# Three fp16 passes for the attended values of the second attention, and a normalization spread over two turns of the second mixture

## The chip, the core and the metric

The kernel runs on one core of a Trainium2 chip. Five engines work side by side, each through its own queue in order: TensorE (PE, with its weight loads as PEld), VectorE (DVE), ScalarE (ACT), GpSimd (POOL) and SyncE (SP), which only issues transfers here. They wait for one another through semaphores. The metric is the device time of one execution in microseconds, the median of several runs.

## What is computed

A small language model of two layers on 16 batch elements of 1024 tokens with 64 features: embedding with a convolution, softmax attention, a mixture of experts, and then the two stages that the change touches:

```python
# second attention (per batch element; xn is the RMS-scaled input)
uv = silu(xn @ W_uv + b_uv);  u, v, base = uv[:, :128], uv[:, 128:256], uv[:, 256:]
q = base * gamma[0] + beta[0];  k = base * gamma[1] + beta[1]
attn = square(relu(q @ k.T * 128 ** -0.5))           # 1024 x 1024, no softmax
h = h + (u * (attn @ v)) @ W_o + b_o
# second mixture: two experts and their weights are chosen for each batch element
y = w0 * expert_i0(x) + w1 * expert_i1(x)
h = h + layer_norm(y + x) * gamma + beta
```

## The kernel before

The residual `h` stays in SBUF for the whole program, 128 partitions by 128 tiles by 64 features, 8 tiles to a batch element. Stages follow each other with a barrier between them.

**Second attention, `emit_attention1`.** One turn of the loop (`turns`, `body`) is one batch element `b`; two turns make a loop body, so that buffers alternate by parity. Inside a turn, `m` runs over 8 tiles of 128 keys. TensorE writes the scores of tile `m` into one of two PSUM tiles `sps` as three fp16 passes a half (high by high, high by low, low by high, line 1384), and behind it attends to tile `m - 1`, an fp32 product of `v_sb` and `a_sb` added up in the PSUM tile `ops` over the turn (line 1395). Between the two, VectorE takes the relu and the scale from PSUM (line 1483) and ScalarE squares in place (line 1517). The next element is prepared in the same turn, behind tiles 1 to 4: TensorE transposes the scaled input `xn` into `pps` (1406), then makes base, u (1414) and v (1409) from `xT`, one after the other through the single PSUM tile `pps`, each emptied by ScalarE. VectorE writes q and k in full and in fp16 (1490, 1492), GpSimd subtracts to get their low parts (1360). GpSimd also stages `xn` (1353, three steps) and centres the previous element's result (1364). The previous element's gated output (1460) is projected at tile 5 (1423) and added to `h` at tile 6 (1464, 1466), where its mean and variance follow (1471 to 1477).

What sets the order is the code of each engine's `body`: every engine runs its instructions in the order written, and `take()` counts the semaphore values waited for. Scores of the next turn wait for both low parts (`qk_ready`).

**Second mixture, `emit_experts`.** One turn `i` is again a batch element: GpSimd gathers the two experts' weights for `i + 2` (1776), TensorE runs both experts for `i`, and VectorE finishes `i - 1`: adds (1889), takes and subtracts the mean (1891 to 1893), prepares the weights of `i + 1` (1897 to 1905), sums ScalarE's squares (1909), multiplies by gamma (1912), waits for GpSimd's power of -0.5 (1789), multiplies by it (1914) and adds beta (1915). GpSimd adds the result into `h` (1791) and prepares the next residual `base` (1795).

Of the kernel before, what the change touches and what calls it, by code (L numbers as in the profile page):

```python
# [124 lines left out]
def attention1_weights(ctx, nc, wuv, buv, gam, bet, wo, bo):  # L125
    w = Weights(ctx, nc, "a1")
    w.uv = w.tensor("wuv", [D + 1, 3 * S1], (lambda t: t[0:D, :], wuv), (lambda t: t[D:D + 1, :], buv.unsqueeze(0)))
# [1162 lines left out]

def emit_attention1(nc, h_sb, stats, ident, w):
    mean, var, r1, r2 = (stats[:, i, :] for i in range(4))
    with ExitStack() as ctx:
        sb = lambda name, shape, dt=F32: ctx.enter_context(nc.sbuf_tensor(name, shape, dt))
        w_sb, gb, wo_sb, bo_sb = w.uv, w.gb, w.wo, w.bo
        xn = sb("xn1", [P, TILES, D])
        xT = sb("xT1", [D + 1, T])
        base = sb("base", [P, T])
        u_sb, v_sb = ([sb(f"{n}1_{i}", [P, T]) for i in range(2)] for n in "uv")
# [4 lines left out]
        a_sb = [sb(f"a1_{i}", [P, T]) for i in range(2)]  # L1304
# [13 lines left out]
        base_done = s("base_done1")  # L1318
        split = s("split1")
        qk_ready = s("qk_ready1")  # L1320
# [3 lines left out]
        s_done = s("s_done1")  # L1324
        relu_done = s("relu_done1")
        a_ready = s("a_ready1")
        o_done = s("o_done1")
        gated_done = s("gated_done1", 1)
        chain = s("dve_chain1")
        pool_done = s("pool_done1")  # L1330
        block = ctx.enter_context(nc.Block())

        def turns(eng, body):
# [3 lines left out]
            with eng.Fori(0, (NB - 2) // 2) as i:  # L1337
                body(i * 2 + 1, 1, True, True, settle=False)
                body(i * 2 + 2, 0, True, True)
            body(NB - 1, 1, True, False)  # L1340

        @block.gpsimd
        def _(pool):
            xn_free.open(pool)

            def body(b, par, has_prev, has_next, settle=True):
                if has_next:
                    nxt = 0 if b is None else b + 1
                    pool.wait_ge(xn_free.sem, xn_free.take())
                    x = xn[:, :, :]  # L1350
                    for n, (src, stat, op) in enumerate(((batch(h_sb, nxt), mean, ALU.subtract), (x, r1, ALU.mult),
                                                         (x, r2, ALU.mult))):
                        ins = nc.gpsimd.tensor_tensor(x, src, wide(batch(stat, nxt), D), op)
                        if n < 2:
                            ins.then_inc(pool_done.sem, 1)
                            pool.wait_ge(pool_done.sem, pool_done.take())
                    ins.then_inc(xn_ready.sem, 1)
                    for i in range(2):
                        pool.wait_ge(split.sem, split.take())
                        nc.gpsimd.tensor_tensor(low[i][1 - par][:, :], full[i][:, :], high[i][1 - par][:, :],  # L1360
                                                ALU.subtract).then_inc(qk_ready.sem, 1)
                for at in ([b - 1] if has_prev else []) + ([b] if b is not None and not has_next else []):
                    pool.wait_ge(mean_done.sem, mean_done.take())
                    nc.gpsimd.tensor_tensor(centred[:, :, :], batch(h_sb, at), wide(batch(mean, at), D),
                                            ALU.subtract).then_inc(centred_done.sem, 1)
                if settle:
                    for q in (xn_free, pool_done, split, mean_done):
                        q.settle(pool)
# [3 lines left out]
        def _(pe):  # L1372
            p_free.open(pe)
            gated_done.open(pe)
            w.wait(pe)
# [12 lines left out]
            def attend(par, m):  # L1388
                pe.wait_ge(a_ready.sem, a_ready.take())
                if m == 0:  # L1390
                    pe.wait_ge(gated_done.sem, gated_done.take())
                    pe.wait_ge(p_free.sem, p_free.taken + 1)
# [7 lines left out]
            def operand(kind):  # L1400
# [3 lines left out]
                if kind == "xT":  # L1404
                    for t in range(TILES):
                        last = nc.tensor.transpose(pps[0:D, t * P:(t + 1) * P], xn[:, t, :], ident[:, :])
                elif kind == "v":
                    for t in range(TILES):
                        last = nc.tensor.matmul(pps[:, t * P:(t + 1) * P], xT[:, t * P:(t + 1) * P],
                                                w_sb[:, S1:2 * S1], start=True, stop=True)  # L1410
                else:
                    col = 0 if kind == "u" else 2 * S1
                    for j in range(2):
                        last = nc.tensor.matmul(pps[:, j * HALF:(j + 1) * HALF], w_sb[:, col:col + S1],
                                                xT[:, j * HALF:(j + 1) * HALF], start=True, stop=True)
                        if kind == "base" and j == 0:
                            last.then_inc(xn_free.sem, 1)
# [9 lines left out]
            def body(b, par, has_prev, has_next, settle=True):  # L1427
                for m in range(TILES):
                    if b is not None:
                        scores(par, m)  # L1430
                        if m:
                            attend(par, m - 1)
                        elif has_prev:
                            attend(1 - par, TILES - 1)
                    if has_next and 1 <= m <= 4:
                        operand(("xT", "base", "u", "v")[m - 1])
                    if m == 5 and has_prev:
                        project()
                if b is not None and not has_next:
# [548 lines left out]
```

## Time and profile before

| | us |
|---|---|
| median of 3 runs (3010.32 to 3012.48) | 3011.26 |
| the profiled execution, its own time | 3009.74 |
| its span in the profile | 3007.9 |
| second attention, 2250 to 2806 | 556 |
| second mixture with its routing, 2806 to 3008 | 202 |

Over the span TensorE is busy 89%, VectorE 71%, ScalarE 65%, GpSimd 39%; the mean granted clock of TensorE is 0.955 of full speed. A share of busy time is an average over stages with different limits, so it is read by stage. The ends of matmuls are modelled and they overlap; the distance from one start to the next tells what one costs. A duration that is longer than that of its like tells that the instruction was held up after it started.

### The profile page before, as it was taken

To read this page: it belongs to the slowest core of one execution; us is meant where nothing else is said; L and a number is where in the kernel's file an instruction comes from. 1 tells how busy PE (TensorE), PEld (TensorE's weight loads), DVE (VectorE), ACT (ScalarE), POOL (GpSimd) and SP (SyncE) were. 2 spreads that over 40 slices of the span, in tenths; PEclk is the share of its full clock that TensorE was granted. 3 is DMA by queue.
4 is the path that set the end of the run, shared out by engine and by line. 5 is a ranking of instruction groups with operands and counts; after the bars stand their busy time and mean duration, and the time that the engine had idled before them with its cause. 6 is when DMAs were issued, how large, how long until landed. Compare 5 with 4: busy or idle time off the path is not lost. (4 is left out here: it accounts for less than half of the span.)

```text
span 3007.9 us, 49452 instructions
## 1 busy us (share of the span) xinstructions
PE 2669.9 (89%) x18838; PEld 1056.3 (35%) x18838; DVE 2121.7 (71%) x2984; ACT 1962.6 (65%) x2875; POOL 1165.0 (39%) x1062
## 2 busy tenths in 40 slices
PE   6883999999999999999999589999979999999375
PEld 4441232322233232223332234444434445544221
DVE  3444989999998999899899755555544555555577
ACT  2233999999999999999999445655553344333253
POOL 5552443333244333323432244544532222221366
PEclk9995999999999999999999789999998999999697
DMA  7651211111111111111111022121210000000011
GB/s 200 176 162 29 50 44 34 49 42 40 37 49 46 32 47 42 42 34 49 49 32 40 1 65 78 57 85 57 71 43 1 0 0 0 0 0 0 11 53 49
DMA packets 87005, 142.49 MB, mean 47 GB/s; under 512 B 28257, under 2 KB 30498, under 8 KB 86946
## 3 DMA queue, kind: packets, MB, share of 16 engines
q1 hardware_dynamic: 75170, 99.74, 12.4%
q0 software_dynamic: 11776, 41.97, 4.8%
q8 instruction: 36, 0.59, 0.1%
q14 instruction: 23, 0.19, 0.0%
HBM read 78.19 MB, written 4.72 MB: 28 GB/s over the span
## 5 line engine op out<-in xcount | busy, mean ns | idle before, releaser
L750 DVE TENSOR_REDUCE nmax<-ring 128x1 f32<-128x1024 f32 x1024 | 1191.3, 1210 | 125.4 <-PE ring L676 122.5
L798 ACT ACTIVATE exps<-ring,nmax 128x1024 f32<-128x1024 f32 x1024 | 1141.0, 1115 | 112.1 <-DVE nmax L750 110.6
L676 PE MATMUL ring<-k_stack,q_stack 96*128 96x512 f16 x2048 | 624.5, 387 | 57.5 <-ACT exps L798 28.1
L690 PE MATMUL outT<-exps,vz 128*32 128x256 f32 x8192 | 640.7, 391 | 0.9 <-DVE gated L762 0.5
L832 POOL TENSOR_TENSOR vz<-v,rz 128x128 f32<-128x128 f32 x257 | 102.8, 400 | 893.3 <-DVE rz L757 829.8
L1087 ACT ACTIVATE hid<-hps,b 128x1024 f32<-128x1024 f32 x256 | 285.1, 1114 | 199.1 <-PE hps L1028 197.8
L690 PEld LDWEIGHTS outT<-exps,vz 128*32 128x32 f32 x8192 | 169.1, 108 | 418.5 <-issue 392.7
L1483 DVE TENSOR_SCALAR a<-sps 128x1024 f32<-128x1024 f32 x128 | 156.2, 1220 | 212.7 <-PE sps L1384 210.4
L1517 ACT ACTIVATE a<-a 128x1024 f32<-128x1024 f32 x128 | 135.3, 1057 | 254.8 <-DVE a L1483 254.8
L676 PEld LDWEIGHTS ring<-k_stack,q_stack 96*128 96x128 f16 x2048 | 122.7, 98 | 469.6 <-ACT exps L798 329.7
L1038 PE MATMUL yps<-hid,w 128*64 128x512 f32 x1024 | 267.0, 600 | 1.2 <-ACT hid L1087 1.2
L1395 PE MATMUL ops<-a,v 128*128 128x512 f32 x512 | 243.5, 598 | 10.4 <-ACT a L1517 9.8
L1144 POOL TENSOR_TENSOR acc<-acc,term 128x512 f32<-128x512 f32 x112 | 142.5, 1272 | 242.5 <-DVE term L1271 241.4
L1028 PE MATMUL hps<-xs,w1h 128*64 128x512 f16 x1024 | 198.3, 381 | 1.0 <-issue 0.9
L798 ACT ACTIVATION_READ_ACCUMULATOR exps<-ring,nmax 128x1 f32 x1024 | 198.2, 194 | 0.0
L1028 PE MATMUL hps<-xs,w1l 128*64 128x512 f16 x1024 | 198.1, 380 | 0.0
L1271 DVE SCALAR_TENSOR_TENSOR term<-yps,b,wb 128x512 f32<-128x512 f32 x112 | 84.0, 750 | 131.0 <-PE yps L1038 113.5
L247 POOL DMA_INDIRECT win<-in_table,idx x128 | 121.7, 951 | 85.9 <-PE psT L265 60.0
L1360 POOL TENSOR_TENSOR a_ql<-a_q,a_qh 128x1024 f16<-128x1024 f32 x16 | 42.1, 2630 | 282.8 <-DVE a_qh L1492 282.8
L265 PE MATMUL psT<-ident,win 128*128 128x128 f32 x640 | 95.0, 291 | 52.3 <-DVE winT L372 26.8
L844 POOL TENSOR_TENSOR split_lo<-split_in,split_hi 128x1024 f16<-128x1024 f32 x64 | 136.6, 2134 | 11.4 <-POOL split_hi L838 11.4
L372 DVE COPY winT<-psT 128x640 f32<-128x640 f32 x64 | 52.7, 823 | 124.1 <-PE psT L265 123.9
(247 smaller groups left out, 3539.5 us busy)
## 6 DMA issues: line engine op xcount, KB each, us to landing
wb<-m_spread SPq DMA_DIRECT2D x256, 128.0 KB, 3.0
q_stack<-split_hi SPq DMA_DIRECT2D x256, 64.0 KB, 2.0
k_stack<-split_hi SPq DMA_DIRECT2D x256, 64.0 KB, 2.0
q_stack<-split_lo SPq DMA_DIRECT2D x128, 64.0 KB, 2.0
k_stack<-split_lo SPq DMA_DIRECT2D x128, 64.0 KB, 2.0
out_h<-h SPq DMA_DIRECT2D x16, 256.0 KB
win<-in_table,idx POOLq DMA_INDIRECT x128, 3.9
n_stack<-split_hi SPq DMA_DIRECT2D x16, 128.0 KB, 2.2
```

The lines of the kernel that those rows point to most:

```text
L676: last = nc.tensor.matmul(tile[:, j * HALF:(j + 1) * HALF], q_st[e.group][:, e.head, e.tile * P:(e.tile + 1) * P], k_st[e.group][:, e.head ...
L690: last = nc.tensor.matmul(outT[h * DH:(h + 1) * DH, quarter], vz[:, e.n % EG, h * DH:(h + 1) * DH], e_sb[:, e.n % EG, h, quarter], start=f ...
L750: nc.vector.tensor_reduce(nmax[:, e.head:e.head + 1], ring[e.slot][:, :], axis=AX.X, op=ALU.max, negate=True).then_inc(max_done.sem, 1)
L798: nc.scalar.activation(e_sb[:, k, e.head, :], tile[:, :], ACT.Exp, bias=nmax[:, e.head:e.head + 1], scale=1.0, accum_out=zsum[:, k, e.head ...
L844: nc.gpsimd.tensor_tensor(lo[i][:, :], split_in[i][:, :], hi[i][:, :], ALU.subtract).then_inc(split_done.sem, 1)
L1028: last = nc.tensor.matmul(hps[ht % 2][half, cols], w1[:, ht, half], xs[par][:, cols], start=(n == 0), stop=(n == 1), skip_group_check=True)
L1038: last = nc.tensor.matmul(yps[expert % 2][half * D:(half + 1) * D, :], w2_sb[:, ht, :], hid[ht % 2][:, half * HALF:(half + 1) * HALF], sta ...
L1087: nc.scalar.activation(hid[ht % 2][:, :], hps[ht % 2][:, :], ACT.Gelu, bias=b1_sb[:, ht:ht + 1], scale=1.0 / WS).then_inc(gelu_done.sem, 1)
L1144: step(nc.gpsimd.tensor_tensor(acc[:, :], acc[:, :], term[e % 2][:, :], ALU.add))
L1395: last = nc.tensor.matmul(ops_[:, cols], v_sb[par][:, m * P:(m + 1) * P], a_sb[m % 2][:, cols], start=(m == 0), stop=(m == TILES - 1), ski ...
L1483: nc.vector.tensor_scalar(a_sb[m % 2][:, :], sps[m % 2][:, :], 0.0, S1 ** -0.5, ALU.max, ALU.mult).then_inc(relu_done.sem, 1)
L1517: nc.scalar.activation(a_sb[m % 2][:, :], a_sb[m % 2][:, :], ACT.Square).then_inc(a_ready.sem, 1)
```

## The change

Attention. The squared scores and v are each held as an fp16 high part and an fp16 low part, and attending becomes three fp16 passes a half in place of one fp32 product. ScalarE still squares in fp32 (`a_f`, ring of 4); GpSimd converts to the high part (`high_part`, `a_h`); VectorE subtracts to get the low part (`low_part`, `a_l`). TensorE attends three tiles behind the scores (`AHEAD = 3`) and gets a semaphore of its own for a free PSUM tile (`s_free`, which ScalarE raises once it has seen the relu). The writing of q and k in full and in fp16 moves from VectorE to ScalarE (`split_part`), spread over tiles 3, 4 and 6; v is written twice by ScalarE, and GpSimd makes its low part (`split_values`). The input is held as fp16 high and low parts side by side in one 128-column tile, so that its transpose is an fp16 matmul with an fp16 identity and the projections are two fp16 passes each, with weights scaled by WS and split once in advance; for v a third pass adds the bias. GpSimd stages the input of `b + 2` in five steps spread over tiles 0 to 3 and 5. The projection of the previous element moves from tile 5 to tile 3, its addition and mean from tile 6 to tiles 3 and 4, the squares and the variance into tiles 6 and 7.

```diff
 TensorE
+                pe.wait_ge(s_free.sem, s_free.take())
...
-                    last = nc.tensor.matmul(ops_[:, cols], v_sb[par][:, m * P:(m + 1) * P], a_sb[m % 2][:, cols],
-                                            start=(m == 0), stop=(m == TILES - 1), skip_group_check=True)
+                    for n, (v, a) in enumerate(((vh, a_h), (vl, a_h), (vh, a_l))):
+                        last = nc.tensor.matmul(ops_[:, cols], v, a[m % RINGA][:, cols], start=(m == 0 and n == 0),
+                                                stop=(m == TILES - 1 and n == 2), skip_group_check=True)
...
-                        last = nc.tensor.matmul(pps[:, j * HALF:(j + 1) * HALF], w_sb[:, col:col + S1],
-                                                xT[:, j * HALF:(j + 1) * HALF], start=True, stop=True)
+                        first = nc.tensor.matmul(pps[:, cols], uvh[:, col:col + S1], xs[:, cols], start=True, stop=False)
+                        last = nc.tensor.matmul(pps[:, cols], uvl[:, col:col + S1], xs[:, cols], start=False, stop=True)
 VectorE
+            def low_part(m):
+                r = m % RINGA
+                dve.wait_ge(ah_done.sem, ah_done.take())
+                nc.vector.tensor_tensor(a_l[r][:, :], a_f[r][:, :], a_h[r][:, :], ALU.subtract).then_inc(a_ready.sem, 1)
...
+                        if m >= 2 or has_prev:
+                            low_part((m - 2) % TILES)
 GpSimd
+            def high_part(m):
+                pool.wait_ge(af_done.sem, af_done.take())
+                nc.gpsimd.tensor_copy(a_h[m % RINGA][:, :], a_f[m % RINGA][:, :]).then_inc(ah_done.sem, 1)
 ScalarE
+                    elif m == 3:
+                        act.drain().then_inc(base_done.sem, 1)
+                        act.wait_ge(base_done.sem, base_done.take())
+                        split_part(0, high[0][nxt][:, :])
+                        split_part(0, full[0][:, :]).then_inc(split.sem, 1)
...
+                    elif m == 6:
+                        split_part(1, full[1][:, :]).then_inc(split.sem, 1)
+                        act.drain().then_inc(v_split.sem, 1)
```

Mixture. Variance, power, gamma, beta and the addition into `h` of element `i - 1` move from turn `i` to the next one (`prev2`), with a semaphore `z_free` that VectorE waits for before it writes `z` again; the store of the output moves with them, and one more turn stands at the end.

```diff
+                if prev2:
+                    dve.wait_ge(squared.sem, squared.take())
+                    link(nc.vector.reduce_sum(zv[par][:, :], sq[:, :, :], AX.X))
...
                 if prev:
                     zb, mb = z[nxt][:, :, :], zm[:, :]
+                    dve.wait_ge(z_free.sem, z_free.take())
```

GpSimd in one attention turn. Before, in the loop (`a_ql`, `a_kl` are the low parts of q and k, `xn` the staged input, `a_centred` the centred result):

```order
L1353 TENSOR_TENSOR xn<-h,stats 128x512
L1353 ISA [waits pool_done1]
L1353 TENSOR_TENSOR xn<-xn,stats 128x512
L1353 ISA [waits pool_done1]
L1353 TENSOR_TENSOR xn<-xn,stats 128x512
L1360 TENSOR_TENSOR a_ql<-a_q,a_qh 128x1024 [waits split1]
L1360 TENSOR_TENSOR a_kl<-a_k,a_kh 128x1024 [waits split1]
L1364 ISA [waits mean_done1]
```

And now, tiles 4 to 7 of a turn (`a_h<-a_f` is the conversion):

```order
L1390 CAST a_h<-a_f 128x1024 [waits af_done1,pool_done1]
L1394 TENSOR_TENSOR a_ql<-a_q,a_qh 128x1024 [waits split1]
L1390 CAST a_h<-a_f 128x1024 [waits af_done1]
L1385 TENSOR_TENSOR xn<-x_f,xn 128x8x64
L1404 ISA [waits pool_done1,mean_done1]
L1404 TENSOR_TENSOR a_centred<-h,stats 128x512
L1390 CAST a_h<-a_f 128x1024 [waits af_done1]
L1394 TENSOR_TENSOR a_kl<-a_k,a_kh 128x1024 [waits split1]
L1390 CAST a_h<-a_f 128x1024 [waits af_done1]
L1399 TENSOR_TENSOR v_l<-v_f,v_h 128x1024 [waits v_split1]
```

A conversion now stands ahead of every other piece of GpSimd's work, and the low part of k stands behind the centring.

VectorE in the same turn, before, tiles 3 to 6:

```order
L1483 TENSOR_SCALAR a_0<-sps 128x1024 [waits s_done1]
L1490 TENSOR_SCALAR a_q<-base,gb 128x1024 [waits base_done1]
L1492 TENSOR_SCALAR a_qh<-base,gb 128x1024
L1490 TENSOR_SCALAR a_k<-base,gb 128x1024
L1492 TENSOR_SCALAR a_kh<-base,gb 128x1024
L1483 TENSOR_SCALAR a_1<-sps 128x1024 [waits s_done1]
L1483 TENSOR_SCALAR a_0<-sps 128x1024 [waits s_done1]
L1464 TENSOR_TENSOR a_proj<-pps,bo 128x512 [waits proj_done1]
```

And now, tiles 2 to 4 (`a_l` is the low part of the squared scores):

```order
L1546 TENSOR_TENSOR a_l<-a_f,a_h 128x1024 [waits ah_done1]
L1576 TENSOR_SCALAR a_f<-sps 128x1024 [waits s_done1]
L1550 TENSOR_TENSOR a_gated<-ops,u_0 128x1024 [waits o_done1]
L1546 TENSOR_TENSOR a_l<-a_f,a_h 128x1024 [waits ah_done1]
L1576 TENSOR_SCALAR a_f<-sps 128x1024 [waits s_done1]
L1554 TENSOR_TENSOR a_proj<-pps,bo 128x512 [waits proj_done1]
L1557 ISA [waits dve_chain1]
L1557 TENSOR_TENSOR h<-h,a_proj 128x512
L1546 TENSOR_TENSOR a_l<-a_f,a_h 128x1024 [waits ah_done1]
L1576 TENSOR_SCALAR a_f<-sps 128x1024 [waits s_done1]
```

Each relu now has the subtraction for the tile two before it ahead of it on VectorE, and the four writes of q and k are gone from there.

## Rows read from the trace of the kernel before

**Rows 1.** Windows by stage: busy us of PE, PEld, DVE, ACT, POOL; clock; DMA.
```profile
2250.00:2806.00 556.00, 528.77 (x2048) 270.32 (x2048) 293.72 (x294) 211.64 (x211) 142.31 (x96) 0.97 0.00 0
...
2840.00:3008.00 168.00, 104.63 (x388) 35.83 (x388) 113.53 (x259) 72.50 (x100) 108.47 (x97) 0.81 0.16 50
```

**Rows 2.** Tile pps: duration ns min/median/max, first and last start.
```profile
L1524 ACT ACTIVATE base<-pps x16: 1024/1024/1024, 2262.8 to 2746.1; 128x1024 f32<-128x1024 f32 x16
```

**Rows 3.** Timeline in one attention turn: start us, duration us, engine, line.
```profile
2410.67 0.38 PE L1384 MATMUL sps<-a_ql,a_kh 128*128 128x512 f16 x1
...
2410.89 0.38 PE L1384 MATMUL sps<-a_qh,a_kl 128*128 128x512 f16 x1
...
2411.75 1.88 PE L1395 MATMUL ops<-a,v 128*128 128x512 f32 x4
...
2413.47 1.88 PE L1414 MATMUL pps<-xT,wuv 65*128 65x512 f32 x4
...
2424.00 0.81 DVE L1490 TENSOR_SCALAR a_k<-base,gb 128x1024 f32<-128x1024 f32 x1
2424.17 2.63 POOL L1360 TENSOR_TENSOR a_ql<-a_q,a_qh 128x1024 f16<-128x1024 f32 x1 [17.58 <-DVE a_qh L1492]
...
2424.73 2.62 DVE L1492 TENSOR_SCALAR a_kh<-base,gb 128x1024 f16<-128x1024 f32 x1
...
2427.27 1.21 DVE L1483 TENSOR_SCALAR a<-sps 128x1024 f32<-128x1024 f32 x1
...
2427.42 2.13 POOL L1360 TENSOR_TENSOR a_kl<-a_k,a_kh 128x1024 f16<-128x1024 f32 x1 [0.63 <-DVE a_kh L1492]
```

**Rows 4.** Groups by line, second attention: busy us, mean ns | idle before, releaser.
```profile
L1483 DVE TENSOR_SCALAR a<-sps 128x1024 f32<-128x1024 f32 x128 | 156.2, 1220 | 212.7 <-PE sps L1384 210.4 <-issue 2.2
L1517 ACT ACTIVATE a<-a 128x1024 f32<-128x1024 f32 x128 | 135.3, 1057 | 254.8 <-DVE a L1483 254.8
...
L1353 POOL TENSOR_TENSOR xn<-xn,stats 128x512 f32<-128x512 f32 x32 | 33.4, 1043 | 5.7 <-POOL xn L1353 5.4
...
L1423 PE MATMUL pps<-wo,a_gated 128*128 128x64 f32 x256 | 30.5, 272 | 1.3 <-DVE a_gated L1460 1.3
```

**Rows 5.** Source view of line 1889, VectorE, second mixture.
```profile
L1889 DVE TENSOR_TENSOR m_z<-m_yps,m_base x16: 680/683/692, 2860.6 to 2996.1; 128x512 f32<-128x512 f32 x16
```

**Rows 6.** Groups by line, second mixture, 2845 to 3008 us.
```profile
L1776 POOL DMA_INDIRECT m_w<-in_m_table,m_idx x32 | 33.0, 1031 | 9.8 <-POOL m_idx L1772 5.0 <-issue 4.9
L1789 POOL TENSOR_TENSOR m_rstd<-m_zv,m_half 128x8 f32<-128x8 f32 x16 | 30.3, 1893 | 13.7 <-DVE m_zv L1910 13.1
...
L1914 DVE TENSOR_TENSOR m_z<-m_z,m_rstd 128x512 f32<-128x512 f32 x16 | 11.1, 692 | 27.5 <-POOL m_rstd L1789 27.5
```

**Rows 7.** Timeline of the mixture around one blocked subtraction.
```profile
2906.73 1.28 POOL L1795 TENSOR_TENSOR m_base<-y_all,m_b2s 128x512 f32<-128x512 f32 x1
...
2906.86 1.70 DVE L1893 TENSOR_TENSOR m_z<-m_z,m_zm 128x512 f32<-128x512 f32 x1
```

**Rows 8.** Timeline of TensorE in the first attention, fp16, 128 columns each.
```profile
316.48 0.22 PE L713 MATMUL ring<-wn_hi,n_stack 128*128 128x128 f16 x1
316.54 0.22 PE L713 MATMUL ring<-wn_lo,n_stack 128*128 128x128 f16 x1
```

**Rows 9.** Groups by line, whole program: copy and conversion on GpSimd.
```profile
L838 POOL TENSOR_TENSOR split_hi<-split_in,one 128x1024 f16<-128x1024 f32 x64 | 121.2, 1894 | 6.1 <-ACTq L809 6.1
...
L1109 POOL COPY xn<-xn 128x512 f32<-128x512 f32 x16 | 9.8, 611 | 2.5 <-POOL acc L1144 2.3
```

**Rows 10.** Windows of 2 us in the mixture, columns as in the first group.
```profile
2878.00:2880.00 2.00, 0.33 (x4) 0.09 (x1) 1.93 (x3) 0.00 (x0) 2.00 (x2) 1.00 0.00 0
2880.00:2882.00 2.00, 0.00 (x0) 0.00 (x0) 1.97 (x7) 0.80 (x2) 1.72 (x3) 0.86 0.35 131
...
2886.00:2888.00 2.00, 2.00 (x6) 0.29 (x4) 1.93 (x4) 0.69 (x1) 0.84 (x1) 0.50 0.00 0
2888.00:2890.00 2.00, 1.94 (x11) 0.60 (x8) 1.93 (x3) 0.94 (x2) 2.00 (x3) 0.93 0.23 87
```

More of the change, by code:

```diff
@@ new lines, in centre, with body @@
+            def centre(at):
+                pool.wait_ge(mean_done.sem, mean_done.take())
+                nc.gpsimd.tensor_tensor(centred[:, :, :], batch(h_sb, at), wide(batch(mean, at), D),
+                                        ALU.subtract).then_inc(centred_done.sem, 1)
+            for n in range(5):
+                stage_part(0, n)
+            def body(b, par, has_prev, has_next, settle=True, stage=True):
+                ahead = 1 if b is None else b + 2
+                for m in range(TILES):
+                    if b is not None:
+                        high_part(m)
+                    if stage and m <= 3:
+                        stage_part(ahead, m)
+                    if m == 4 and has_next:
+                        split_low(0, par)
+                    if m == 5:
+                        if stage:
+                            stage_part(ahead, 4)
+                        if has_prev:
+                            centre(b - 1)
+                    if m == 6 and has_next:
+                        split_low(1, par)
+                    if m == 7 and has_next:
+                        split_values(par)
+                if b is not None and not has_next:
+                    centre(b)
@@ L1511, in _, with square, split_part, body @@
             w.wait(act)
-            def body(b, par, has_prev, has_next, settle=True):
+            def square():
+                act.wait_ge(centred_done.sem, centred_done.take())
+                nc.scalar.activation(centred[:, :, :], centred[:, :, :], ACT.Square).then_inc(squared.sem, 1)
+            def split_part(i, out):
+                return nc.scalar.activation(out, base[:, :], ACT.Identity, bias=gb[:, i + 2:i + 3],
+                                            scale=gb[:, i:i + 1])
+            def body(b, par, has_prev, has_next, settle=True, stage=True):
+                nxt = 1 - par
                 for m in range(TILES):
@@ L1532, in body @@
+                if b is not None and not has_next:
+                    square()
                 if settle:
-                    for q in (p_done, relu_done, centred_done):
+                    for q in (p_done, relu_done, centred_done, base_done):
                         q.settle(act)
@@ L1735, in emit_experts @@
         z_ready = s("z_ready")
+        z_free = s("z_free", 2)
         h_ready = s("h_ready")
@@ L1796, in body @@
                                             ALU.add).then_inc(base_ready.sem, 1)
+                if prev2:
+                    pool.wait_ge(z_ready.sem, z_ready.take())
+                    nc.gpsimd.tensor_tensor(batch(h_sb, i - 2), batch(h_sb, i - 2), z[par][:, :, :],
+                                            ALU.add).then_inc(h_ready.sem, 1)
+                    pool.drain().then_inc(z_free.sem, 1)
                 if settle:
@@ L1916, in body @@
                 if settle:
-                    for q in (base_ready, out_done, squared, rstd_ready, chain):
+                    for q in (base_ready, out_done, squared, rstd_ready, chain, z_free):
                         q.settle(dve)
```

252 lines of the change are left out of this document (150 added, 102 removed).

## The prediction

> **What bounds the kernel now.** I read the pages in the order stage, engine, turn, wait. The busy time by stage [rows 1] puts 556 us into the second attention, with TensorE busy 529 us of it at a granted clock of 0.97, and 168 us into the second mixture, with VectorE and GpSimd busiest and TensorE's clock at 0.81. Everything before 2250 us is untouched by the diff. The reader is to see that the two changed stages have different limits.
>
> Second attention: ScalarE's Silu of "base" runs once in each turn (one batch element), 16 times from 2262.8 to 2746.1 us [rows 2], so a turn takes 483.3/15 = 32.2 us. TensorE's work in a turn, by the starts in the order of time [rows 3] and the groups of the stage [rows 4]: a 512-column fp16 pass occupies 0.215 us, so the 48 passes of the scores take 10.3 us; the four fp32 passes of an attended tile start 1.72 us ahead of what follows, so attending takes 8 x 1.72 = 13.8; the u and base projections, 8 such passes, 3.4; v, xT and the projection out some 1.8, 0.9 and 1.9. That is 32.1 of 32.2: TensorE is the bound, and VectorE (156 us in L1483, 210 us waiting for scores) and ScalarE are far from it. GpSimd's three kinds of work, four of 1.04 us and two of 2.63 and 2.13, sum to 8.9 us a turn.
>
> Second mixture: VectorE starts L1889 16 times from 2860.6 to 2996.1 [rows 5], 9.03 us a turn. In it VectorE waits 27.5/16 = 1.7 us for GpSimd's power L1789 [rows 6], and L1893 takes 1.70 us where GpSimd's L1795 runs; its like, L1914, takes 0.69 [rows 6, 7].
>
> **The change, attention, engine by engine.** TensorE: attend becomes 6 fp16 passes a tile, 1.29 us for 1.72; u and base 8 passes, 1.72 us for 3.4; v and xT 32 matmuls of 128 columns at 0.056 us [rows 8], 1.8 us for 2.7. Sum 10.3 + 10.3 + 1.7 + 1.8 + 1.9 = 26.0 us, 6.1 less. If TensorE stayed the bound, 14 turns would give back 85 us.
>
> What replaces it: each 128x1024 tile now goes VectorE (relu, 1.22, L1483) -> ScalarE (square, 1.06, L1517) -> GpSimd (fp16 copy, new) -> VectorE (subtraction for the low part, new) -> TensorE. ScalarE gets four scale-and-bias writes and one more Silu, 5.2 us at 1.02 to 1.06 each; its sum of 18 us stays covered. VectorE loses four writes (5.0 us with the blocked one) and gets 8 subtractions. No row has this one; L1914 (both inputs in SBUF, 512 columns) takes 0.69 and L1483 (1024 columns) 1.22, so I take 1.22, with twice 0.69 as the upper end. VectorE then has 23.7 us of work. GpSimd gets 8 conversions of 1024 columns, one of 512, one half-width subtraction and v's low part. The conversion has bounds on both sides: a 512-element copy takes 0.61 us, so 1024 take at most 1.22, or about 1.04 if some 0.2 of it is fixed, as for two-input work (1.28 at 512 in L1795, 2.13 at 1024 in L1360 [rows 3, 7]); the form that multiplies by a column of ones and writes fp16, which the first attention uses for the same purpose, takes 1.89 [rows 9]. I take 1.04, since it is one input in and one out. The Trainium skill ("GPSIMD Engine Reference", Engine selection) calls one-input work on GpSimd roughly line-rate; that is the same end, and by it the third rival would fall away. GpSimd's turn: 8.3 (conversions) + 3.1 + 0.6 + 1.2 (staging, L1353 at 1.04 each; the half-width subtraction as L1795) + 3 x 2.13 (low parts, L1360) + 1.0 (centring) = 20.6 us.
>
> Each of the three fits into 26 us. But VectorE and GpSimd don't run these side by side. In [rows 3] GpSimd's L1360 starts at 2424.17 while VectorE's SBUF-to-SBUF L1490 runs to 2424.81, and takes 2.63 instead of 2.13; VectorE's L1492 starts at 2424.73 and takes 2.62 where L1490, of the same size, takes 0.81, and ends 0.55 after GpSimd. [rows 7] show the same for a subtraction with both inputs in SBUF. L1483, which reads PSUM, took 1.21 at 2427.27 under L1360: free. The Trainium skill ("SBUF — State Buffer", Who interferes with whom) states this as an exclusive lock on a shared port pair, held for the whole instruction, for VectorE instructions with two SBUF inputs against any GpSimd instruction that reads SBUF. The rows show it for two-input GpSimd work; for the one-input conversion no row here does. I take it to be held like its neighbours; if it were not, 22.7 us would pass one after the other in a turn, and the first rival would decide. With it, 20.6 + 8 x 1.22 + 0.69 = 31.0 us of a turn must pass one after the other, less 0.14 at each contended hand-over (2.63 against 2.13 after 0.64 of overlap), some 2 us: 29 us at least, 3 above TensorE.
>
> **Where it waits.** I laid one turn out with these durations, hand-overs 0.03 to 0.2 us, zero at the end of the first relu. Scores of tile 0 run from -2.5. TensorE is then the path through four steps, and the projection of the previous element ends at 11.0. VectorE waits for it, adds it, subtracts, and ends relu 4 at 15.4, mean at 16.4, relu 5 at 18.9, relu 6 (behind the low k/q subtraction) at 23.0. Then a chain that was not there before: GpSimd stages and centres until 25.9, ScalarE squares (26.6) and only then writes k in full (27.7), GpSimd's low k waits for VectorE's subtraction and ends at 30.5, and tile 0's scores of the next turn need it. They end at 31.9, the relu at 33.1. In the kernel before, GpSimd's low k was done at 2429.6 and waited for by nobody. A turn is 33.1 us at full clock, of which TensorE idles 6.6 in one piece, 24.0 to 30.6. Letting GpSimd win the port instead of VectorE gives 32.9.
>
> **Clock.** In [rows 10] TensorE works 0.33 us of the slice from 2878 and nothing of the next, and falls to half clock (1.2 GHz) at about 2881; it works again from 2882.4 and is at half clock into the slice from 2888, some 5.7 us longer. An idle piece of 6.6 us in each turn should do so each time, and the first steps behind it are those in which TensorE is the path: 5 to 7 us at half clock cost 2.5 to 3.4 us, less what is hidden. I take 2.5: **35.6 us a turn**, +3.4.
>
> Of the 15 turns the first lacks half of the work, so 14 x 3.4 = +48. The first operands: the weights' split on VectorE and a fifth staging step come before the first transpose, then shorter matmuls at half clock: +1. The last tile's longer chain, relu to attend +2, against an end turn with less to do, -3: -1.
>
> **The change, mixture.** The power moves under the next batch's first half, so 1.7 us of VectorE's wait goes. Late next: GpSimd, with two gathers and their gaps 2.7, the index copy 0.2 to 0.4, L1795 and the addition into h 1.28 each, the power 1.89 [rows 6], with hand-overs 7.9 us, and the new wait z_free, in which VectorE's first addition waits for GpSimd's addition into h and a drain. Behind that wait on VectorE stand the weights' preparation and with it TensorE. Laid out: addition and variance to 1.5, the power to 3.4 with the mean's scaling held behind it, gathers to 6.2, gamma and the rest against L1795 to 8.3. I take 8.4, -0.65 x 12 = -8; the extra last turn adds the previous batch's three multiplications and its addition, +2. Sum -6.
>
> **Sum.** Profiled run 3009.7 (1.5 below the median of 3011.3; I predict the median): +48 +1 -1 -6 = +42, so **3053 us**. A measurement here tells 0.2%, 6 us, from none.
>
> **Rivals.** (1) The port is held less than I think, or the low parts come early enough: turns of 29 to 31.5 us (29.2 is the chain alone with nothing blocked: scores 6 end at 22, then 5.5 to low k, then 1.3). That gives 14 x -3.2 to -0.7 and -6: 2960 to 2995. For it: I priced several hand-overs by single rows. Against: even at 29.2 TensorE idles 3 us in a piece, and the clock gives part of it back. Pure TensorE bound, 26 us a turn: 2920. (2) Full clock in spite of the gaps: 33.1 a turn, +13 - 6: about 3018. Against it is the gap in [rows 10], which is shorter. (3) The conversion costs 1.89 like the two-input form: +6.8 us a turn on the port, 2 to 5 of it felt: 14 x 2 to 14 x 5 on top, 3080 to 3125. (4) The mixture does not gain, since GpSimd is the next bound at 9 us: +8 on any case. That the change doesn't do what it says I exclude: the order rows show each move.
>
> **How the numbers follow.** Main case, 34.5 to 36.5 us a turn (3038 to 3066): 0.42. Full clock (3005 to 3037): 0.15, half of it within 6 us. Port and chain lighter, rival 1: 0.28, and pure TensorE bound 0.04. Dear conversion: 0.11. Faster by over 0.2%: 0.32; same 0.09; slower 0.59. Leaving out the lower third of rival 1 and the dear conversion's upper half gives 2975 to 3085 us.
>
> **What would show it.** Right: TensorE's longest wait in a turn is at tile 0's scores, about 6 us for GpSimd's low k; granted clock below 0.9 in the stage; VectorE's low-part subtraction at a mean over 1.5 against 1.22 alone; TensorE busy below 80%. Wrong: conversions off 1.04, subtractions that overlap GpSimd at 1.22, turns under 32 us, or scores waiting for the relu and not for low k. In the mixture L2038 should not wait for the power, and L2016 should wait for h.

## The result and the profile after

| | before | after |
|---|---|---|
| median of 12 runs each, us | 3012.31 | 3020.43 |
| the profiled execution, its own time, us | 3009.74 | 3015.87 |
| its span, us | 3007.9 | 3014.1 |
| full attention turn (13 of them), us | 33.11 | 34.09 |
| full mixture turn (12 of them), us | 9.17 | 8.64 |

The ratio is 1.0028 (95% interval 1.0019 to 1.0037): slower, by 8.1 us, small but outside the interval. The forecast was 3053: the direction was right, the size was not (+42 forecast, +8 measured). Two runs of x_hact, below, took 3732 and 9172 us at a granted clock of 0.73 and 0.52 and are left out of every time here.

Windows of the kernel after, columns as in [rows 1]: the attention stage, its full turns alone, the mixture.

```profile
2250.00:2806.00 556.00, 447.66 (x2398) 223.04 (x2398) 422.13 (x356) 294.33 (x286) 384.24 (x269) 0.88 0.00 0
2309.00:2752.00 443.00, 364.01 (x1976) 182.68 (x1975) 341.56 (x287) 240.10 (x234) 316.32 (x222) 0.90 0.00 0
2840.00:3014.00 174.00, 109.23 (x420) 39.26 (x419) 141.53 (x269) 72.94 (x102) 112.17 (x99) 0.76 0.15 49
```

Against [rows 1] TensorE's busy time in the attention stage falls from 529 to 448 us, its clock from 0.97 to 0.88, VectorE's rises from 294 to 422, GpSimd's from 142 to 384. The work went as planned; the time did not go with it.

For the length of a full turn I now take ScalarE's first square of tile 0 in two turns, 13 apart (timeline: start us, duration us). First the kernel before, then after.

```profile
2306.94 1.06 ACT L1517 ACTIVATE a<-a 128x1024 f32<-128x1024 f32 x1 [1.96 <-DVE a L1483]
...
2737.36 1.06 ACT L1517 ACTIVATE a<-a 128x1024 f32<-128x1024 f32 x1 [2.00 <-DVE a L1483]
```

```profile
2309.39 1.06 ACT L1616 ACTIVATE a_f<-a_f 128x1024 f32<-128x1024 f32 x1 [4.85 <-DVE a_f L1576]
...
2752.51 1.06 ACT L1616 ACTIVATE a_f<-a_f 128x1024 f32<-128x1024 f32 x1 [5.63 <-DVE a_f L1576]
```

(2737.36 - 2306.94)/13 = 33.11 us before, (2752.51 - 2309.39)/13 = 34.09 after. The 32.2 of the prediction was 483.3/15 over all starts of L1524 [rows 2]. Before, the first three of these are:

```profile
2262.78 1.02 ACT L1524 ACTIVATE base<-pps 128x1024 f32<-128x1024 f32 x1 [2.57 <-PE pps L1414]
2285.11 1.02 ACT L1524 ACTIVATE base<-pps 128x1024 f32<-128x1024 f32 x1 [1.12 <-PE pps L1414]
2316.32 1.02 ACT L1524 ACTIVATE base<-pps 128x1024 f32<-128x1024 f32 x1 [1.12 <-PE pps L1414]
```

The first distance is 22.3 us, as its first part has no element to attend to; the second is 31.2, as no earlier element has to be finished; the other 13 are 33.1 on average. The piecewise balance, from the squares: start to the first square +5.4 us, first turn -3.0, 13 full turns +12.7, the turn after them -1.5, the last element +3.8, together +17.4; routing and mixture -11.2; sum +6.2, which is the difference of the two spans. Edges read from single spans are less sure than turns: the profiled run of x_mix, which has the attention of before, reaches its first square 3.6 us later than before does. Counted from the stage's own first instruction, the start costs 6.2 us more than before, both in the kernel after and in x_attn.

One full turn of the kernel after, where it waits (timeline; behind a row stands the idle time before it and what ended it).

```profile
2477.97 1.23 DVE L1576 TENSOR_SCALAR a_f<-sps 128x1024 f32<-128x1024 f32 x1 [4.82 <-PE sps L1450]
...
2488.56 1.89 PE L1496 MATMUL pps<-wo,a_gated 128*128 128x64 f32 x16
...
2493.31 1.21 DVE L1576 TENSOR_SCALAR a_f<-sps 128x1024 f32<-128x1024 f32 x1
...
2497.83 3.02 DVE L1546 TENSOR_TENSOR a_l<-a_f,a_h 128x1024 f16<-128x1024 f32 x1
2499.71 2.03 POOL L1390 CAST a_h<-a_f 128x1024 f16<-128x1024 f32 x1
2500.77 1.21 DVE L1576 TENSOR_SCALAR a_f<-sps 128x1024 f32<-128x1024 f32 x1
...
2504.79 1.03 POOL L1390 CAST a_h<-a_f 128x1024 f16<-128x1024 f32 x1
2505.41 1.23 ACT L1607 ACTIVATE a_k<-base,gb 128x1024 f32<-128x1024 f32 x1
2506.72 2.12 POOL L1394 TENSOR_TENSOR a_kl<-a_k,a_kh 128x1024 f16<-128x1024 f32 x1 [0.90 <-ACT a_k L1607]
2506.79 3.12 DVE L1546 TENSOR_TENSOR a_l<-a_f,a_h 128x1024 f16<-128x1024 f32 x1 [0.46 <-issue]
2508.89 0.61 PE L1450 MATMUL sps<-a_qh,a_kh 128*128 128x512 f16 x1 [5.44 <-POOL a_kl L1394]
2511.67 1.23 DVE L1576 TENSOR_SCALAR a_f<-sps 128x1024 f32<-128x1024 f32 x1 [1.76 <-PE sps L1450]
...
2540.64 2.73 POOL L1394 TENSOR_TENSOR a_kl<-a_k,a_kh 128x1024 f16<-128x1024 f32 x1 [0.90 <-ACT a_k L1607]
```

The first relu of this turn ended at 2479.20 (first row). Low k (L1394) ends at 2508.84, 29.6 us later, for which I had forecast 30.5; TensorE has idled 5.44 us for it, forecast 6.6. The last row is low k of the next turn. Up to the eleventh full turn two kinds alternate: here low k starts 0.07 us ahead of VectorE's subtraction and takes 2.12 us, and the turn is 33.7 us; in the next the subtraction comes first, low k takes 2.73 and ends 30.5 us after the first relu, and the turn is 34.5. The conversion takes 1.03 alone and 2.03 beside a subtraction, and the subtraction 3.02 and 3.12 beside GpSimd, where it takes 1.22 alone (2512.82 in the same timeline).

Groups by line of the attention stage after: busy us, mean ns, idle before.

```profile
L1546 DVE TENSOR_TENSOR a_l<-a_f,a_h 128x1024 f16<-128x1024 f32 x126 | 211.4, 1678 | 3.6 <-issue 2.4 <-POOL a_h L1390 1.1
L1390 POOL CAST a_h<-a_f 128x1024 f16<-128x1024 f32 x126 | 182.1, 1445 | 142.0 <-ACT a_f L1616 141.9
L1576 DVE TENSOR_SCALAR a_f<-sps 128x1024 f32<-128x1024 f32 x127 | 154.6, 1217 | 88.8 <-PE sps L1450 88.7
L1450 PE MATMUL sps<-a_qh,a_kh 128*128 128x512 f16 x256 | 105.3, 411 | 87.2 <-POOL a_kl L1394 87.2
```

The subtraction's mean is 1.68 us, the conversion's 1.45; the relu, which reads PSUM, keeps its 1.22 of [rows 4]. TensorE waits 87.2 us for low k, 5.5 in each of 16 turns.

Windows of 2 us around that wait.

```profile
2504.00:2506.00 2.00, 0.00 (x0) 0.00 (x0) 1.42 (x2) 1.13 (x2) 1.82 (x2) 0.99 0.00 0
2506.00:2508.00 2.00, 0.00 (x0) 0.00 (x0) 1.54 (x2) 1.69 (x2) 1.28 (x1) 0.50 0.00 0
2508.00:2510.00 2.00, 1.10 (x3) 0.43 (x4) 1.92 (x1) 0.00 (x0) 2.00 (x2) 0.50 0.00 0
2510.00:2512.00 2.00, 2.00 (x6) 0.75 (x5) 0.33 (x1) 0.00 (x0) 2.00 (x2) 0.50 0.00 0
2512.00:2514.00 2.00, 2.00 (x9) 0.79 (x8) 2.00 (x2) 0.97 (x1) 0.90 (x1) 0.80 0.00 0
```

TensorE stands still in the slice from 2504; the clock is half (1.2 GHz) from the next one on and full again at 2512.7. TensorE worked at half clock for only 3.8 us here, where I had taken 5 to 7.

The mixture after, groups by line from 2840 us on.

```profile
L2016 DVE TENSOR_TENSOR m_z<-m_yps,m_base 128x512 f32<-128x512 f32 x16 | 11.1, 691 | 10.6 <-PE m_yps L1952 6.9 <-POOLq L1917 3.6
L2038 DVE TENSOR_TENSOR m_z<-m_z,m_rstd 128x512 f32<-128x512 f32 x16 | 13.2, 826 | 2.1 <-POOL m_rstd L1906 1.6
L2039 DVE TENSOR_TENSOR m_z<-m_z,m_beta 128x512 f32<-128x512 f32 x16 | 25.2, 1576 | 0.5
```

The wait for the power has gone from 27.5 us [rows 6] to 1.6. The new wait, L2016 for GpSimd's drain (POOLq L1917), costs 3.6 us in all. L2039 takes 1.58 us on average where the same addition took 0.69 before (L1915): it now runs beside GpSimd's L1911 and is held, as L1893 was in [rows 7].

### The profile page after: what moved, and what is told of

Same layout as the page of the kernel before. It is cut to its first block and busy times, and to the rows that moved or that the text cites. A ratio compares the mean times of both kernels' runs of the same rounds, so it can differ in the third digit from the quotient of the medians.

```text
span 3014.1 us, 50863 instructions
## 1 busy us (share of the span) xinstructions
PE 2594.2 (86%) x19222; PEld 1010.3 (34%) x19222; DVE 2272.6 (75%) x3059; ACT 2048.8 (68%) x2955; POOL 1406.7 (47%) x1238
## 5 line engine op out<-in xcount | busy, mean ns | idle before, releaser
L1616 ACT ACTIVATE a_f<-a_f 128x1024 f32<-128x1024 f32 x128 | 135.3, 1057 | 224.9 <-DVE a_f L1576 222.1
L1390 POOL CAST a_h<-a_f 128x1024 f16<-128x1024 f32 x128 | 185.2, 1447 | 143.7 <-ACT a_f L1616 143.6
L1576 DVE TENSOR_SCALAR a_f<-sps 128x1024 f32<-128x1024 f32 x128 | 155.8, 1217 | 88.8 <-PE sps L1450 88.7
L1546 DVE TENSOR_TENSOR a_l<-a_f,a_h 128x1024 f16<-128x1024 f32 x128 | 213.8, 1670 | 4.6 <-issue 2.4
L1450 PE MATMUL sps<-a_qh,a_kh 128*128 128x512 f16 x256 | 105.3, 411 | 87.2 <-POOL a_kl L1394 87.2
```

The lines of the kernel that those rows point to most:

```text
L1390: nc.gpsimd.tensor_copy(a_h[m % RINGA][:, :], a_f[m % RINGA][:, :]).then_inc(ah_done.sem, 1)
L1546: nc.vector.tensor_tensor(a_l[r][:, :], a_f[r][:, :], a_h[r][:, :], ALU.subtract).then_inc(a_ready.sem, 1)
L1576: nc.vector.tensor_scalar(a_f[m % RINGA][:, :], sps[m % 2][:, :], 0.0, (S1 * VALUE_SCALE) ** -0.5, ALU.max, ALU.mult).then_inc(relu_done.s ...
```

## The experiments

All times are medians, ratios are to the kernel before in the same session. A full attention turn is measured as above; the clock is that of the windows 2309 to 2752 us (2680 or 2700 where turns are short). x_nosub and x_order_nosub leave out the subtraction for the low part of the squared scores, so their results lack it; they rest on two runs each.

| run | us | ratio, 95% interval | turn, us | clock |
|---|---|---|---|---|
| after | 3020.4 | 1.0019 to 1.0037 | 34.09 | 0.90 |
| x_attn | 3028.7 | 1.0041 to 1.0072 | 34.15 | 0.90 |
| x_mix | 3002.1 | 0.9958 to 0.9980 | 33.11 | 1.00 |
| x_klow | 2996.2 | 0.9934 to 0.9965 | 32.78 | 1.00 |
| x_fill | 2997.8 | 0.9938 to 0.9968 | 32.60 | 1.00 |
| x_hact | 3016 to 3019 | none | 33.91 | 0.92 |
| x_hact_klow | 2996.2 | 0.9933 to 0.9966 | 32.78 | 1.00 |
| x_nosub | 2952.2 | 0.9783 to 0.9823 | 29.78 | 0.96 |
| x_order | 2965.0 | 0.9832 to 0.9862 | 30.66 | 1.00 |
| x_order_nosub | 2896.8 | 0.9603 to 0.9639 | 25.96 | 1.00 |
| x_best | 2961.8 | 0.9817 to 0.9844 | 30.26 | 1.00 |
| x_best2 | 2941.5 | 0.9761 to 0.9788 | 28.76 | 1.00 |

**The two halves alone** (x_attn: `emit_experts` of before; x_mix: `emit_attention1` and its weights of before).

> The change's attention with the mixture of the kernel before. Theory: the two parts add up. From the trace of the changed kernel against that of before, attention with its start and tail costs +17 us and the mixture gives back 11, so this one takes about 3010 + 17 = 3027 us in a profiled run, ratio 1.0055 (1.004 to 1.007), with full attention turns of 34.1 us. Rival: the mixture's gain is owed to how the attention leaves the cores (TensorE's clock at its start): then the mixture of before also gets faster behind the new attention, and the whole takes about 3020.

> The kernel before with the change's mixture alone. Theory: the mixture's turn is 8.65 us instead of 9.17 whatever the attention is, in all -11 us: 2999 us in a profiled run, ratio 0.9963 (0.995 to 0.998), attention turns of 33.1 us as before. Rival: the parts don't add up, -4 or less. Rival, that GpSimd is the next bound at about 9 us: no gain.

x_attn is 1.0057 times before, +16.9 us; x_mix 0.9969, -9.7. They add to +7.2, against +8.1 for both: the parts add up within the intervals, and the mixture's turn is 8.64 us behind either attention. The gain of the mixture hid over half of the attention's loss.

**Low k one tile earlier.**

```diff
 GpSimd, tile 5
+                        if has_next:
+                            split_low(1, par)
                         if stage:
                             stage_part(ahead, 4)
...
-                    if m == 6 and has_next:
-                        split_low(1, par)
 ScalarE
                     elif m == 5:
+                        split_part(1, full[1][:, :]).then_inc(split.sem, 1)
...
                     elif m == 6:
-                        split_part(1, full[1][:, :]).then_inc(split.sem, 1)
```

> The changed kernel with the low part of k one tile earlier: ScalarE writes k in full at tile 5, ahead of v, and GpSimd subtracts behind conversion 5, ahead of staging and centring. Nothing else changes and no work goes. Theory (the chain to low k sets the turn): TensorE's wait at tile 0's scores for GpSimd falls from 5.5 us a turn to under 3.5, the turn from 34.1 to 30 to 31.5 us, the whole by 35 to 55 us, to 2960 to 2985. Rival (the shared port is the bound: 31.0 us of VectorE and GpSimd work in a turn that pass one after the other, plus the waits around them): the wait only moves to another tile, the turn stays over 33, the whole within 15 us of the changed kernel. Rival (clock): TensorE's granted clock in the stage rises from 0.88 to over 0.93 in the first case and stays under 0.9 in the second.

**Clock alone.** 24 needless matmuls in TensorE's gap.

```diff
 TensorE, end of tile 7
+                    if m == 7 and b is not None and has_next:
+                        pe.wait_ge(p_free.sem, p_free.take())
+                        for _ in range(24):
+                            last = nc.tensor.matmul(pps[:, 0:HALF], ones[:, :], xs[:, 0:HALF], start=True, stop=True)
+                        last.then_inc(p_free.sem, 1)
```

> The changed kernel with 24 needless fp16 matmuls of 512 columns (5.2 us at full clock) at the end of each turn, in the 5.5 us in which TensorE waits for low k, into the PSUM tile that is free then. What is computed stays the same. Theory: the half clock behind that gap costs 1 to 1.9 us a turn (nine passes at 0.43 us instead of 0.215, some of it hidden), so the turn goes from 34.1 to about 33.1, which is the turn laid out by hand at full clock, granted clock in the stage from 0.88 to over 0.97, the whole -14 to -25 us: 2993 to 3005. Rival (the half clock is hidden behind the other engines' chain): no change, 3016 to 3020. Rival (the clock costs the 2.5 us of the prediction): turn of 31.6, the whole -35.

TensorE in x_fill, timeline:

```profile
2501.09 5.34 PE L1515 MATMUL pps<-a_xs,ones 128*128 128x512 f16 x24
2506.70 0.39 PE L1450 MATMUL sps<-a_qh,a_kh 128*128 128x512 f16 x1 [0.28 <-POOL a_kl L1394]
```

The gap is filled, low k is still waited for (0.28 us), the clock stays at 1.00, and the turn goes from 34.09 to 32.60. So the half clock behind the gap costs 1.5 us a turn, within the 1 to 1.9 expected, and without it the whole takes 22.6 us less. At full clock the new turn would thus be 0.5 us shorter than the 33.11 of before: what makes it longer is the clock. x_klow gives 32.78, also at full clock: against x_fill it gains nothing. Low k is early there, and TensorE waits for it only 5.6 us in 13 turns, but the turn is no shorter: other waits have taken its place. Timeline of x_klow, one turn:

```profile
2531.69 2.13 POOL L1385 TENSOR_TENSOR xn<-x_f,xn 128x512 f16<-128x512 f32 x1
2534.14 1.04 POOL L1404 TENSOR_TENSOR a_centred<-h,stats 128x512 f32 x1 [0.31 <-POOL xn L1385]
2535.21 0.63 ACT L1604 ACTIVATE a_centred<-a_centred 128x512 f32<-128x512 f32 x1 [4.15 <-POOL a_centred L1404]
2535.99 0.69 DVE L1568 TENSOR_REDUCE stats<-a_centred 128x512 f32 x1 [2.05 <-ACT a_centred L1604]
```

VectorE stands 2.05 us at the variance, in front of everything queued behind it, for ScalarE's square of the centred result, which now has low k and staging ahead of it on GpSimd. Neither expectation was met whole: 32.78 is neither 30 to 31.5 nor over 33, and the clock rose where the port rival wanted it low. What part the port has in it is the question of the next runs.

**Conversion on ScalarE** (x_hact), and with low k early too (x_hact_klow).

```diff
 ScalarE
+                        nc.scalar.activation(a_h[m % RINGA][:, :], a_f[m % RINGA][:, :], ACT.Square)
                         nc.scalar.activation(a_f[m % RINGA][:, :], a_f[m % RINGA][:, :],
                                              ACT.Square).then_inc(af_done.sem, 1)
 GpSimd
-                    if b is not None:
-                        high_part(m)
 VectorE, low_part
-                dve.wait_ge(ah_done.sem, ah_done.take())
+                dve.wait_ge(af_done.sem, af_done.take())
```

> The changed kernel with the fp16 conversion taken from GpSimd: ScalarE squares the relu twice, first into the fp16 high part, then in place into fp32 (8 more squares of 1.06 us a turn, ScalarE then about 25.5 of work), and GpSimd keeps 12.3 us. What is computed stays the same. Theory (VectorE and GpSimd share a port and do their SBUF work one after the other, 31.0 us a turn, and that is what holds the turn at 32.6 to 32.8 us with the clock full): now only 12.3 + 10.5 = 22.8 us share it, TensorE's 26.0 and ScalarE's 25.5 are next, turn 28 to 30.5 us, the subtraction's mean falls from 1.67 to under 1.4 us, the whole 2935 to 2975 us. Rival (the turn is held by the dependence from one turn to the next through low k, not by the port): low k still stands behind the centring and full k on ScalarE, ScalarE is now fuller, turn 31.5 to 33, the whole 2985 to 3005. Rival (ScalarE becomes the bound, since the free PSUM tile is told by ScalarE too): turn over 33, slower than the changed kernel.

> Both edits: conversion on ScalarE and the low part of k one tile earlier. Port theory: as the kernel with the conversion on ScalarE alone or up to 1 us a turn less (28 to 30), since TensorE's wait at tile 0 is shorter. Chain theory: this is where the gain comes, 29 to 31 here against 31.5 to 33 with the first edit alone.

x_hact has two times, 3015.9 and 3019.2 us, and no interval; its turn is read from the trace. Now only 22.8 us a turn have to pass the port, by the sums of the prediction, and the turn is 33.91: nothing gained. The first rival's mechanism shows, low k's place in the order, though the turn is over its 31.5 to 33, as the gap and with it the half clock stayed (timeline of x_hact):

```profile
2546.33 0.62 ACT L1602 ACTIVATE a_centred<-a_centred 128x512 f32<-128x512 f32 x1
2546.85 1.23 ACT L1605 ACTIVATE a_k<-base,gb 128x1024 f32<-128x1024 f32 x1
...
2548.16 2.74 POOL L1394 TENSOR_TENSOR a_kl<-a_k,a_kh 128x1024 f16<-128x1024 f32 x1 [6.09 <-ACT a_k L1605]
...
2550.95 0.61 PE L1448 MATMUL sps<-a_qh,a_kh 128*128 128x512 f16 x1 [4.51 <-POOL a_kl L1394]
```

GpSimd is idle 6.09 us before low k, since full k stands at the end of tile 6 in ScalarE's order, behind the centred square. With both edits the turn is 32.78 again, and VectorE waits 3.8 us a turn at the variance, the same second chain as in x_klow: both expectations failed, for they knew of one chain only.

```profile
L1566 DVE TENSOR_REDUCE stats<-a_centred 128x512 f32 (+1 forms) x13 | 8.9, 686 | 49.7 <-ACT a_centred L1602 49.7
```

**No subtraction at all**, in the order of the kernel after: `low_part` only raises `a_ready`, the low part stays zero.

> The changed kernel without VectorE's subtraction of the low part of the squared scores: the low part stays at zero, so the result lacks it, and TensorE still runs the third pass over it. GpSimd keeps all of its 20.6 us a turn, VectorE loses 9.8 of its 23.7. Port theory: the conversions now take 1.04 us each (mean 1.45 before), nothing stands in their way, turn 26.5 to 29 us at full clock, the whole 2915 to 2955 us. Rival (GpSimd's own work in its order, or the chain to low k, holds the turn): turn 31 us or more although the port is free.

29.78 us, between the two expectations: 4.3 less than the kernel after, conversions at 1.04 throughout, but TensorE still waits for low k (34.6 us in 15 turns), the clock is 0.96, and its own 26 us are not reached. The whole, 2952.2 us, lies in the port theory's range, the turn does not. With x_klow and x_hact this says that neither the port nor the order sets the turn alone.

**Both chains removed, port untouched** (x_order): low k early, the fifth staging step in GpSimd's idle 3.5 us, the subtraction for tile 2 in VectorE's wait for the projection.

```diff
 (on top of x_klow) GpSimd
                     if stage and m <= 3:
                         stage_part(ahead, m)
+                        if m == 3:
+                            stage_part(ahead, 4)
...
-                        if stage:
-                            stage_part(ahead, 4)
 VectorE
-                        if m >= 2 or has_prev:
+                        if (m >= 2 or has_prev) and m != 4:
                             low_part((m - 2) % TILES)
...
+                    if m == 3 and b is not None:
+                        low_part(2)
                     if m == 3 and has_prev:
                         add_projection(b - 1)
```

> The changed kernel in another order, no work added or taken away, conversion on GpSimd: full k and low k at tile 5 as in the run with the low part of k earlier; the last staging step from tile 5 to tile 3, where GpSimd waits 3.5 us for ScalarE; VectorE's subtraction for tile 2 ahead of the projection's addition, into the 1.2 to 1.8 us in which it waits for TensorE. In the run with k earlier (32.8 us a turn) VectorE waits 2.05 us at the variance for the centring behind low k and staging, and 1.17 at the projection. Theory (the turn is set by chains through the in-order queues, one behind the other): both waits go, turn 30 to 31.5 us, the whole 2955 to 2980. Rival (shared port: 31.0 us must pass one after the other and the waits only show where): turn 32 to 33, the whole 2985 to 3000.

> The changed kernel in the better order (k and staging earlier, 30.8 us a turn), without VectorE's subtraction of the low part of the squared scores; the low part stays zero, so the result lacks it, and the third pass still runs. In the better order VectorE is busy 96% of the stage, with subtractions of up to 3.0 us that GpSimd's work holds up. Theory: once the chains are gone the shared port is the bound, and without the subtraction the turn falls to 26.5 to 28 us, near TensorE's 26.0, the whole 2905 to 2930. Rival: TensorE's wait for xs (1.75 us a turn) and for low k keep it where the run without the subtraction in the changed order stands, 29.5 to 30 us a turn, the whole 2945 to 2955.

x_order takes 30.66 us a turn and 55 us less than after in all, with no work changed: as the theory of the chains expected. Its windows and its subtraction, then the windows of x_order_nosub (columns as above):

```profile
2309.00:2700.00 391.00, 344.57 (x1944) 170.38 (x1944) 374.38 (x282) 237.61 (x232) 338.99 (x218) 1.00 0.00 0
...
L1546 DVE TENSOR_TENSOR a_l<-a_f,a_h 128x1024 f16<-128x1024 f32 x102 | 210.7, 2066 | 2.4 <-issue 2.4
```

```profile
2309.00:2680.00 371.00, 370.93 (x2168) 196.75 (x2166) 199.07 (x200) 261.36 (x255) 286.30 (x237) 1.00 0.00 0
```

In x_order VectorE is busy 374 of 391 us, with the subtraction at a mean of 2.07 us where it takes 1.22 alone, so some 6.8 us of a turn it is held up. The turn of 30.7 us lies between the prediction's serial sum for the port, 31.0, and its least, 29: the port is the likely bound here. Without the subtraction the turn is 25.96 us, less than either expectation, and TensorE is busy 371 of 371: the 26.0 of its work, as the prediction summed it. The run takes away the subtraction's work together with what it holds up, so it does not show the lock alone; but VectorE's 23.7 us of work would fit under TensorE's 26, and so I put the 4.7 us between the two runs down to the lock. While the chain is longer, lightening the port brings 0.2 (x_hact).

**The fastest.** x_best is x_order with the conversion on ScalarE and the centring behind low q; x_best2 moves ScalarE's centred square from tile 6 to behind v at tile 5.

```diff
 ScalarE, x_best2 against x_best
-                    if m == 6 and has_prev:
+                    if m == 5 and has_prev and not has_next:
                         square()
...
                         nc.scalar.activation(v_f[:, :], pps[:, :], ACT.Silu, scale=1.0 / WS).then_inc(p_free.sem, 1)
+                        if has_prev:
+                            square()
```

> The same order with the fp16 conversion on ScalarE, and the centring on GpSimd at tile 4, behind low q, where GpSimd waits 6 us. In the run with both earlier edits (32.7 us a turn) VectorE waits 3.8 us at the variance and 1.8 at the projection. Theory of the chains: those two waits go, turn 28.5 to 30.5 us, next limits TensorE's 26.0 and ScalarE's 25.5 with their waits for each other at base, u and v; the whole 2935 to 2965, the fastest of all. Rival: ScalarE, which also tells TensorE of the free PSUM tile, holds it at 31 to 32.5, the whole 2970 to 2990.

> As the run with the conversion on ScalarE, k earlier and the centring at tile 4, with ScalarE's square of the centred result moved from tile 6 to tile 5, behind v. In that run (30.0 us a turn) ScalarE works without a pause from tile 5 to the centred square, and VectorE waits 2.3 us for it at the variance. Theory of the chains: that wait goes to under 0.7, turn 28.3 to 29.3, the whole 10 to 25 us less, 2937 to 2952. Rival: ScalarE's own row of work is the limit there, since the next conversion comes half a microsecond later: turn 29.7 to 30.1, the whole within 5 us of 2962.

x_best is as expected (30.26 us a turn) and hardly better than x_order. In it VectorE waits 29.9 us in 13 turns at the variance; in x_best2 this is 5.1 in 12 and the turn 28.76 us. Groups by line of the two:

```profile
L1566 DVE TENSOR_REDUCE stats<-a_centred 128x512 f32 (+1 forms) x13 | 8.9, 686 | 29.9 <-ACT a_centred L1604 29.9
```

```profile
L1566 DVE TENSOR_REDUCE stats<-a_centred 128x512 f32 x12 | 8.2, 686 | 5.1 <-ACT a_centred L1604 5.1
```

x_best2 computes what the kernel after computes and takes 2941.5 us: 70 us under before, 79 under after. Turn, wait and time are as expected. It also tells of the port: x_order waits as little at the variance (6.9 us in 12 turns), so the 1.9 us a turn between x_order and x_best2 come with the conversion off the port, though the centring and the square moved as well.

## Why the prediction was right in direction and wrong in size

- **The baseline** ("a turn takes about 483.3/15 = 32.2 us"): wrong. A full turn is 33.11 us; the average took in two shorter distances, 22.3 and 31.2. With +3.4 us as 35.6 - 32.2, 0.9 us of it was this, times 14 = 13 us of the 42. TensorE was still the bound, busy 435 of 443 us, which is 32.5 us a turn; that the sum of its work, 32.1, met the average of 32.2 was chance.
- **Where it waits** (the turn laid out by hand, 33.1 us at full clock, its path through GpSimd's low k): held. Projection end 11.3 us (11.0 forecast), relu 4 at 15.3 (15.4), relu 6 at 22.8 (23.0), low k 29.6 and 30.5 in turns of the two kinds (30.5). At full clock, in x_fill, the two kinds take 32.0 and 33.2 us: the layout's 33.1 is the one in which VectorE has the port first, and the 32.9 given for GpSimd first was 0.9 too much. The mean is 32.60, and the 0.5 us too much is 7 us in the sum.
- **Clock** ("I take 2.5"): the mechanism held, the price was mis-sized. It is 1.5 us a turn, since the half clock met 3.8 us of work instead of 5 to 7: 14 us in the sum. Of the four signs that were to show the prediction right, the clock below 0.9 (0.88 in the stage), the wait for low k and the subtraction's mean came; TensorE busy below 80% did not (448 of 556 us, 81%).
- **Port**: the lock held, for the one-input conversion too (1.03 alone, 2.03 beside a subtraction), and its 29 to 31.0 us fit the 30.7 of x_order. That it does not set this kernel's turn by itself (x_hact) fits the layout, in which the chain stood above that.
- **Conversion** at 1.04 us: exact (1.03), the third rival was nothing. By the Trainium skill ("GPSIMD Engine Reference", Engine selection), which calls one-input work there roughly line-rate, that rival fell away, and the trace agrees.
- **Start and end** ("+1", "-1", and 14 equal turns): measured +5.4 at the start, -3.0 and -1.5 in the first and the last turn with a successor, +3.8 for the last element: +4.7 for the four, and 13 full turns, not 14.
- **The mixture** (-6): -11.2 in the trace, -9.7 with the mixture alone. Per turn -0.53 (forecast -0.65); the rest is at the edges, where I had added 2 us for an extra turn: its first interval is 2.3 us shorter and its end 2.3 shorter too. The rival that GpSimd would be the next bound, with no gain, fell: in the full turns VectorE is the busiest, 94 of 104 us against GpSimd's 76 (2876 to 2980 us), with L2039 held 0.9 us.
- **Rival 2**, full clock at 3018, had a number near the result, but not its mechanism: the clock did fall. That the result met it is luck: the baseline was too low and the mixture gave more. The direction was less sure than it looks, too. The new turn is longer than a full turn of before only by the clock's 1.5 us, and the forecast's +3.4 had 0.9 from the baseline.

The failed step is thus the sum of attention, +3.4 us a turn where it was +0.98, by three of its terms: the baseline, the clock and the layout. From the forecast of +42: baseline -13, clock -14, layout -7, one turn less -1, edges of the attention +5, mixture -5 give +7, against +6.2 between the two spans.

## What to carry to other kernels

Measure a turn between two full turns of the same kind, before and after; an average over all turns takes in the lighter opening ones, and times 14 that was a third of the forecast. When work leaves the bounding engine, lay out the in-order queues of the others and look for the first result that the next turn needs: moving four instructions one or two tiles (x_order) was worth 55 us here, taking a quarter of the load off the shared port (x_hact) nothing as long as the order stood. And one chain removed shows the next of the same length, so judge an edit by the wait that is left, not by the wait that went.

## What was not expected of the hardware

Keeping TensorE at needless work (24 matmuls, 5.34 us a turn) made the kernel 22.6 us faster, as the granted clock of the full turns stayed at 1.00 instead of 0.90. ScalarE's scale-and-bias with both from SBUF took 1.23 us (L1607) where the forecast had up to 1.06. In the turn shown the port passes from one engine to the other at the end of an instruction: the subtraction that starts at 2506.79 takes 3.12 us, 2.05 of them until low k ends at 2508.84, and the conversion that starts at 2508.78 takes 2.04, 1.1 of them until the subtraction ends at 2509.91.
